# Weight preparation merged into the first feed-forward of a macaron block

**Trace summary.** How to read it: one execution, slowest core, us unless ns; L and a number is a source line. 1 busy time by engine, 2 the same in 40 slices (tenths; PEclk the granted TensorE clock), 3 DMA queues, 4 the chain that set the end, 5 groups by cost and what they waited for, 6 DMA issues and landing times. The chain is left out here.

```text
span 546.0 us, 6519 instructions; the slowest of 8 cores (527.8 to 546.0 us)
## 1 busy us (share of the span) xinstructions
PE 514.5 (94%) x2572; PEld 432.6 (79%) x2572; DVE 286.1 (52%) x441; ACT 166.6 (31%) x254; POOL 165.0 (30%) x76
## 2 busy tenths in 40 slices
PE   3795699999999999999999999999999999899997
PEld 3362588888888888888888888798888888799996
DVE  5999753231323133332233539987777421777664
ACT  1127434122212221222232341143312214364541
POOL 0784215111113103131121824202422101367550
PEclk9987678888888899999999999999999999999999
DMA  8996543401203004030022230120000005287631
GB/s 210 287 294 184 169 140 94 138 1 45 70 1 102 14 0 116 1 95 22 1 77 79 60 94 0 48 84 2 1 1 1 1 1 154 80 223 202 166 103 38
DMA packets 29374, 46.42 MB, mean 85 GB/s; under 512 B 1440, under 2 KB 18080, under 8 KB 29088
## 3 DMA queue, kind: packets, MB, share of 16 engines
q1 hardware_dynamic: 29344, 46.01, 30.1%
HBM read 40.24 MB, written 5.77 MB: 84 GB/s over the span
## 5 line engine op out<-in xcount | busy, mean ns | idle before, releaser
L778 DVE TENSOR_TENSOR ffn_hid<-ffn_silu,ffn_lin 128x512 f32<-128x512 f32 (+1 forms) x48 | 28.7, 599 | 135.2 <-PE ffn_lin L661 126.1
L633 POOL TENSOR_TENSOR ffn_wb<-raw,ffn_wb 128x1024 fp32r<-128x1024 f32 x20 | 49.1, 2460 | 126.9 <-ACT ffn_wb L728 126.9
L633 POOL TENSOR_TENSOR wb<-raw,wb 128x1024 fp32r<-128x1024 f32 x16 | 38.7, 2424 | 94.6 <-ACT wb L728 94.6
L791 DVE TENSOR_TENSOR x<-x,ffn_down 128x512 f32<-128x512 f32 x80 | 53.8, 684 | 25.3 <-PE ffn_down L683 25.3
L716 ACT ACTIVATE ffn_hid_hi<-ffn_hid 128x512 fp32r<-128x512 f32 (+1 forms) x48 | 26.9, 561 | 116.4 <-DVE ffn_hid L778 116.4
L780 DVE TENSOR_TENSOR ffn_hid_lo<-ffn_hid,ffn_hid_hi 128x512 fp32r<-128x512 f32 (+1 forms) x48 | 41.7, 869 | 30.1 <-ACT ffn_hid_hi L716 30.1
L1031 PE MATMUL mix_pj<-xt,mix_w 128*128 128x256 f32 (+1 forms) x336 | 56.2, 320 | 1.3 <-PEq L522 1.3
L711 ACT ACTIVATE ffn_silu<-ffn_gate 128x512 f32<-128x512 f32 (+1 forms) x48 | 25.0, 521 | 98.2 <-PE ffn_gate L661 98.1
L1031 PEld LDWEIGHTS mix_pj<-xt,mix_w 128*128 128x128 f32 x336 | 47.4, 190 | 5.5 <-issue 1.7
L659 PE MATMUL ffn_gate<-xt,wb 128*128 128x512 f32 (+1 forms) x96 | 36.1, 376 | 2.9 <-PEq L202 2.1
L660 PE MATMUL ffn_gate<-xt,wb 128*128 128x512 f32 (+1 forms) x96 | 36.0, 374 | 0.0
(11 more groups left out here) (136 smaller groups left out, 1082.6 us busy)
## 6 DMA issues: line engine op xcount, KB each, us to landing
raw<-in_w1g SPq DMA_DIRECT2D x16, 512.0 KB, 3.8
raw<-in_w3g SPq DMA_DIRECT2D x16, 512.0 KB, 6.2
raw<-w2p SPq DMA_DIRECT2D x16, 512.0 KB, 7.4
w2p<-fly SPq DMA_DIRECT2D x8, 512.0 KB, 4.8
fly<-in_w2t SPq DMA_DIRECT2D x3, 1024.0 KB, 11.5
x<-in_x SPq DMA_DIRECT2D x2, 1024.0 KB, 12.6
fly<-in_w2t SPq DMA_DIRECT2D x2, 512.0 KB, 5.2
wx_sb<-in_wxt SPq DMA_DIRECT2D x2, 512.0 KB, 10.3
```

The lines of the kernel that those rows point to most:

```text
L633: nc.gpsimd.tensor_tensor(w_lo[g % 2][m], raw[g % 2][m], w_hi[g % 2][m], ALU.subtract).then_inc(up_lo if m < 2 else down_lo, 1)
L778: nc.vector.tensor_tensor(hid[:, h, :], silu[:, h, :], lin[h][:, 0:width], ALU.mult).then_inc(hid_done, 1)
L791: nc.vector.tensor_tensor(xt, xt, down[t][:, :], ALU.add).then_inc(added, 1)
```

**Starting point.**

- median of 3 runs: 553.09 us (547.84 to 571.14)
- profiled execution, device time: 547.82 us
- its span, slowest core: 546.0 us
- its spans, cores 0 to 7: 528.8, 527.8, 528.8, 529.8, 545.8, 546.0, 529.3, 529.1 us
- granted TensorE clock, cores 0 to 7: 0.984, 0.986, 0.980, 0.981, 0.934, 0.937, 0.983, 0.980
- busy on the slowest core: TensorE, weight loads: 514.5 us (94%), 432.6 us (79%)
- VectorE, ScalarE, GpSimd: 286.1, 166.6, 165.0 us

**Task.**

```python
def ffn(x, W1, W2, W3):              # D = 512, H = 2048
    hidden = silu(x @ W1.T) * (x @ W3.T)
    return fwht(hidden) @ W2.T       # Walsh-Hadamard over H, over sqrt(H)

x = x + 0.5 * ffn(layernorm(x), W1, W2, W3)
xn = layernorm(x) * gamma + beta
w = sigmoid(xn @ Wx @ Ww + bw)
k, v, r = xn @ Wk, xn @ Wv, sigmoid(xn @ Wr)
# per head, over t: state = (1 - w_t) * state + k_t v_t ; y_t = r_t . state
x = x + y @ Wout
x = x + 0.5 * ffn(layernorm(x), W1, W2, W3)
```

**Modification.** The preparation and the first feed-forward become one function. Up products start as soon as the first chunk of tokens is normalized. Steps 0 to 7 hold up products only, and their hidden values are kept in spare buffers. Beside them VectorE takes W2 through four butterfly stages, a quarter at a time, TensorE multiplies each quarter by a 128x128 Hadamard matrix between up products, and ScalarE copies the result out. A quarter holds eight products of 512 columns where it held sixteen, as the fourth stage is no longer done by products. The down products run in steps 8 to 15, two or three steps' worth behind each step's up products. The first two groups of the transformed W2 stay on the chip and the others are stored and loaded again. VectorE makes the low parts of the up weights of groups 0 to 3, GpSimd those of the others and of the down weights but the first. GpSimd has no butterfly stages any more. The 22 idle products at the start are gone. The second feed-forward has a function of its own with the order of work it had.

```diff
-def prepare_weights(nc, sh, x, w1g, w3g, w2t, wxt, ww, had, ident, gamma, beta, bw, w2p, wxw, next_loaded,
-                    w2_stored, wxw_stored):
...
+def first_feed_forward(nc, sh, x_in, w1g, w3g, w2t, wxt, ww, had_in, ident_in, gamma, beta, bw, w2p, wxw, mix_in, early,
+                       mix_w, mix_split):
...
+    SEQ = [(2 * a + b, c) for a in range(NG // 2) for c in range(NC) for b in range(2)]
+    AFTER = {8: (0, 1), 9: (2, 3), 10: (4, 5), 11: (6, 7, 8), 12: (9, 10), 13: (11, 12), 14: (13,), 15: (14, 15)}
+    SLOT = (0, 1, 2, 3, 4, 5, 6, 7, 8, 0, 1, 5, 4, 0, 1, 0)
...
-    STAGES = 3
+    STAGES = 4
     NQ = 4
     DQ = D // NQ
-    QT = 4
-    HALF = NB // 2
-    PARTS = (0, 2, 1, 3)
-    IDLE_PRODUCTS = 22
+    QT = NB // NQ
+    UP_ON_DVE = 4
+    TRANSFORM_AT = {(3, 0): 0, (5, 0): 1, (6, 0): 2, (7, 1): 3}
+    FLY_HI_AT = {(2, 0): 0, (4, 0): 1, (5, 1): 2, (7, 0): 3}
+    UPS_HI_AT = {3: 2, 4: 3, 7: 4, 8: 5, 11: 6, 12: 7}
...
+        fly = [blocks(early[:, i, :]) for i in range(2)]
+        turn = blocks(early[:, 2, :])
+        fly_hi, fly_lo = blocks(eighth(3)), blocks(eighth(4))
+        wx_sb, ww_sb, wxw_sb = (early[:, i, :].rearrange("p (k d) -> p k d", d=D) for i in (5, 6, 7))
+        out_stage = blocks(wb1_f32[:, 4:6, :].rearrange("p a c -> p (a c)"))
+        slots = [(hid_hi[:, s], hid_lo[:, s]) for s in range(2)]
+        slots += [slot_of(eighth(i)) for i in (5, 6, 7)]
+        slots += [slot_of(sh.xn_r[:, :, :].rearrange("p n d -> p (n d)"))]
+        slots += [slot_of(eighth(i)) for i in (0, 2, 1)]
         mix_raw = [sh.third(sh.raw, i) for i in (0, 1, 2, 0)]
...
+            def load_quarter(q):
+                if q >= 2:
+                    sp.wait_ge(fly_lo_ready, q - 1)
+                load(fly[q % 2], w2_v[:, :, q * DQ:(q + 1) * DQ], quarter_loaded[q])
+            def store_quarter(q):
+                sp.wait_ge(copied, NQ * (q + 1))
+                staged = out_stage[:, QT:, :].rearrange("p (g h) d -> p g h d", h=HT)
+                for h in range(HT):
...
+            load(ident[:, :], ident_in, ident_loaded)
+            load_wx(1)
+            load_ups(0)
+            load_quarter(0)
+            load_ups(1)
+            for half in range(2):
+                t = slice(TPC // 2 * half, TPC // 2 * (half + 1))
+                load(x[1][:, t, :], x_v[1][:, t, :], x1_loaded[half])
+            load(had_sb[:, :], had_in, had_loaded)
+            load_quarter(1)
+            for dst, src in ((sh.gamma, gamma), (sh.beta, beta), (sh.bw, bw)):
+                load(dst[:, :], src, consts_loaded)
+            sp.wait_ge(wxw_copied, KD)
+            load(wxw, wxw_sb, wxw_stored)
+            load_ups(2)
+            load_ups(3)
+            load_quarter(2)
+            load_ups(4)
+            store_quarter(0)
+            load_quarter(3)
+            load_ups(5)
+            for q in range(1, NQ):
+                store_quarter(q)
+            for b in range(2):
+                load(w2p[b], raw[b][2], direct_stored)
+            sp.wait_ge(stage_stored, 16 * HT * NQ)
+            sp.wait_ge(direct_stored, 32)
+            load_down(2)
+            load_ups(6)
+            load_down(3)
+            load_ups(7)
+            for g in range(4, NG):
+                load_down(g)
+                if g == 5:
+                    ups_lo(sp, 6, 1)
+                    load(mix_raw[0], mix_in[0], mix_loaded[0])
+            ups_lo(sp, 7, 1)
+            for n in MIX_ORDER[1:]:
+                if n != 3:
+                    down_split(sp, 6 if n == 1 else 7)
+                else:
+                    sp.wait_ge(mix_lo, 1)
+                if n == 2:
+                    sp.wait_ge(wxw_stored, 16)
+                    sp.wait_ge(consts_loaded, 48)
...
+            up_low(5)
+            for g in (1, 2, 3):
+                down_low(g)
+            up_low(6)
+            down_low(4)
+            down_low(5)
+            up_low(7)
+            down_low(6)
             for i, n in enumerate(MIX_ORDER):
                 pool.wait_ge(mix_hi, i + 1)
                 nc.gpsimd.tensor_tensor(mix_split[n][1], mix_raw[n], mix_split[n][0], ALU.subtract).then_inc(mix_lo, 1)
+                if i == 0:
...
+            def transform(q):
+                pe.wait_ge(fly_lo_ready, q + 1)
+                if q == 0:
+                    pe.wait_ge(had_ready, 1)
+                for part in range(NQ):
+                    if q:
+                        pe.wait_ge(copied, NQ * (q - 1) + part + 1)
+                    tiles = slice(QT * part, QT * (part + 1))
+                    nc.tensor.matmul(down[part][:, :], had_r[:, :], fly_hi[:, tiles, :], start=True, stop=False)
+                    nc.tensor.matmul(down[part][:, :], had_r[:, :], fly_lo[:, tiles, :],
+                                     start=False, stop=True).then_inc(had_done, 1)
...
+            small_product(2, 1)
+            small_product(3, 1)
+            pe.wait_ge(xt_ready, TPC)
+            for n in range(STEPS):
+                if n == 2:
+                    pe.wait_ge(xt_ready, 2 * TPC)
+                for h in range(HT):
+                    up(n, h)
+                    if (n, h) == (1, 0):
+                        pe.wait_ge(wxw_copied, KD)
+                        for j in range(TPC):
+                            transposes(j, down[j], TPC + j + 1, transposed)
+                    if (n, h) in TRANSFORM_AT:
+                        transform(TRANSFORM_AT[n, h])
+                for d in AFTER.get(n, ()):
+                    if d == STEPS - 1:
+                        pe.wait_ge(silu_done, HT * STEPS)
+                        for t in range(OT):
+                            transposes(t, gate[t], 2 * TPC + t + 1, own_transposed)
+                    downs(d)
+        @block.scalar
+        def _(act):
...
+            def down_high(g):
+                b = g % 2
+                if g == 0:
+                    act.wait_ge(copied, NQ * NQ)
+                elif g == 1:
+                    act.wait_ge(copied, NQ * NQ)
+                    act.wait_ge(stage_stored, 16 * HT * NQ)
+                else:
+                    last_use = max(n for n in range(STEPS) if SEQ[n][0] == g - 2)
+                    act.wait_ge(down_done, TPC * (last_use + 1))
+                    act.wait_ge(down_loaded[b], 16 * (g // 2))
+                nc.scalar.activation(w_hi[b][2], raw[b][2], ACT.Copy).then_inc(downs_hi, 1)
...
+            def copy_out(q):
+                scale = 0.5 / H ** 0.5
+                cols = slice(q * DQ, (q + 1) * DQ)
+                act.wait_ge(had_done, NQ * q + 1)
+                first = down[0][:, :].rearrange("p (g h d) -> p g h d", g=2, h=HT)
+                nc.scalar.activation(raw[0][2][:, :, cols], first[:, 0], ACT.Copy, scale=scale)
+                nc.scalar.activation(raw[1][2][:, :, cols], first[:, 1], ACT.Copy, scale=scale).then_inc(copied, 1)
+                if q:
+                    act.wait_ge(stage_stored, 16 * HT * q)
+                for part in range(1, NQ):
+                    act.wait_ge(had_done, NQ * q + part + 1)
+                    nc.scalar.activation(out_stage[:, QT * part:QT * (part + 1), :], down[part][:, :].rearrange(
+                        "p (n d) -> p n d", d=DQ), ACT.Copy, scale=scale).then_inc(copied, 1)
...
+            def fly_on(q, *stages):
+                src_dst = (fly[q % 2], turn)
+                for s in stages:
+                    if s == 0:
+                        dve.wait_ge(quarter_loaded[q], 16)
+                    if s or q:
+                        dve.wait_ge(flown, 2 * (STAGES * q + s))
+                    src, dst = (src_dst[(s + i) % 2].rearrange("p (n two h) d -> p n two (h d)", two=2, h=1 << s)
+                                for i in range(2))
+                    for i in range(2):
+                        nc.vector.tensor_tensor(dst[:, :, i], src[:, :, 0], src[:, :, 1],
+                                                (ALU.add, ALU.subtract)[i]).then_inc(flown, 1)
+            def fly_low(q):
+                dve.wait_ge(fly_hi_ready, q + 1)
+                if q:
+                    dve.wait_ge(had_done, NQ * q)
+                nc.vector.tensor_tensor(fly_lo, fly[q % 2], fly_hi, ALU.subtract).then_inc(fly_lo_ready, 1)
...
+            up_low(0, 0)
+            for j in range(TPC):
+                transposed_low(nc, dve, sh.xt[:, 0], first_bank[j], j, xt_hi_ready, j + 1).then_inc(xt_ready, 1)
+            up_low(0, 1)
+            fly_on(0, 0, 1)
+            up_low(1, 0)
+            up_low(1, 1)
+            hidden_tile(0, 0)
+            norm = Norm(nc, dve, ln_step, count, sh)
+            for j in range(TPC):
+                if j % 2 == 0:
+                    dve.wait_ge(x1_loaded[j // 2], 16)
...
+            fly_on(0, 2, 3)
+            hidden_tile(2, 0)
+            fly_on(1, 0)
+            hidden_tile(2, 1)
+            fly_low(0)
+            fly_on(1, 1)
+            hidden_tile(3, 0)
+            up_low(2, 0)
```

(194 more changed lines are left out.)

577 lines of the change are left out of this document (244 added, 333 removed).

**After the run.** Faster: a run takes 5.8% less time than it did.

The changed kernel takes 519.08 us (median of 9 executions, 518.31 to 564.25), the kernel before 553.14 us (10 executions, 547.84 to 588.17). The ratio is 0.9421, with a 95% interval of 0.9345 to 0.9497, and leaves disturbed executions out. The profiled execution took 519.0 us; its cores span 515.1 to 517.2 us, all at a mean granted clock of 0.941 or 0.942.

What follows compares the result with a forecast made beforehand. It took TensorE to bound the kernel after 67.5 us and VectorE before. 42 us saved, less 7, 3 and 10, plus some 3 that vanish, gives 25; 553 less 25 is 528. Predicted 527 us, range 505 to 543.

Steps and rivals of the forecast that it cites:

- The start: Before the first up product: tokens and weights land near 18 us, up products start near 25, about 42 us earlier.
- The transform back on TensorE's path: Among the up products: 32 transform products return to TensorE's path and cost 7 us.
- VectorE paces the first eight steps: Steps 0 to 7: VectorE needs 107 us against TensorE's 95; the order hides part, 10 us charged.
- The butterfly passes: VectorE's work on W2 in the first eight steps: 32 passes at about 1.25 us, 40 us.
- the waits for the copies: VectorE waiting for ScalarE's copy: about 0.7 us in each of 16 hidden tiles, 11 us.
- the other four terms: VectorE in the first eight steps: low parts 10 us, up splits 10, hidden tiles 24, second normalization 12.
- a slow clock after the idle start: TensorE after its idle start: some slow clock adds about 3 us.
- clock and waits that vanish: A gain of some 3 us added to the 22 us left after the charges; no place in the kernel named.
- The low clock of cores 4 and 5: Clock of these two cores: stays as it is under the change; no size given.
- The way to the other side: VectorE's passes stay at 1.9 us (25 more), last quarter reaches down products late (15 to 20): about 566 us; slower 0.03.

**Why the prediction was right, and where its terms were off.**

The main cause is that TensorE's up products begin 42.6 us earlier. In the kernel before TensorE was busy for 40.8 of the first 67.5 us, but with idle products, the product of Wx and Ww, transposes and the transform of W2, and with no up product; the last part of this time it mostly waited while VectorE and GpSimd prepared W2. In the changed kernel, on a core at full clock, the first up product starts at 24.95 us. Core 1 of the kernel before, in the two windows that are not shown above (busy us and instructions of TensorE, weight loads, VectorE, ScalarE and GpSimd, then the clock, the DMA share and GB/s):

```profile
20.00:40.00 20.00, 19.94 (x60) 11.13 (x58) 20.00 (x17) 4.18 (x6) 16.31 (x5) 0.97 0.98 301
...
60.00:67.50 7.50, 5.40 (x22) 4.21 (x21) 3.96 (x9) 3.60 (x7) 0.00 (x0) 0.84 0.49 184
```

When the same changed kernel was made to finish all four quarters of W2 before the first up product, that product started at 78.55 us, 11.0 us later than in the kernel before, and the span was 11.2 us longer than before, although TensorE's savings of work were kept. Between this run and the changed kernel, on cores without the stretch at 0.81, only the order differs, and it is worth 40.8 us (539.0 less 498.2). Less work has a part too: the transform takes 32 products where it took 64, and at the 0.204 us that a further one cost beside the up products, these are some 6.5 us of the 29.6 that the kernel gained, an estimate.

- **The start, said to be near 25 us and 42 us earlier:** right. 24.95 us at full clock, 27.70 on a core with the low clock. What sets it is not what was said, though, the landing of tokens and weights near 18 us and then their normalization. With the products of Wx and Ww taken from the front, the transposes ran from 15.84 us and the first up product at 22.16; in the changed kernel these products hold TensorE until 24.95. That the two come out 3 us apart is luck.
- **The transform back on TensorE's path, 7 us:** right. With the transform products made three times, 64 more, the stretch from the first up product to the mixing grew by 13.1 us, 0.204 us each; the kernel's own 32 are worth 6.5 to 7.3 us.
- **10 us because VectorE paces the first eight steps, 107 us of its work against 95 of TensorE's:** the step that failed. At full clock VectorE was busy 85.5 us in these steps and waited 11.2 us for ScalarE's copies, 97 in all, and TensorE was busy 97.5. The butterfly passes (39.9 us) and the waits for the copies came out as said; the other four terms were 1 to 2 us too high each, and neighbouring instructions of VectorE overlap by some 4 us in all. So nothing was left over for VectorE to pace. TensorE waited 4.3 us for it at full clock, which is the order of the work, and 0.4 us at the low clock. With 16 of the 32 passes left out, 20 us of VectorE's work, only 2.5 us came back. With 16 passes more, 18.3 us were lost. VectorE just fits beside TensorE, so the cost of its work as it stands is about 4 us, not 10. The window of the first eight steps on that core, in the columns above, and what VectorE waited for in it (engine, line, releaser, us in total, times, longest):

```profile
24.95:126.80 101.85, 97.49 (x435) 79.86 (x434) 85.50 (x104) 44.43 (x69) 6.43 (x2) 1.00 0.43 120
...
DVE mix_w L683 <- ACT mix_w L571: 7.0, 10, 0.7
...
DVE ffn_hid_lo L683 <- ACT ffn_hid_hi L571: 2.8, 4, 0.7
DVE xn_r L683 <- ACT xn_r L571: 1.4, 2, 0.7
```

- **3 us for a slow clock after the idle start:** not there. TensorE is busy with the Wx and Ww products from 8.3 us, and on cores without the low stretch the granted clock stays at 1.00 through the first up products. Where these products were moved behind the first up products, the clock did start low, 0.54 to 0.60 from 22 to 26 us. The 3 us of "clock and waits that vanish" on the other side had no row behind them either; the two cancelled, which is luck.
- **The low clock of cores 4 and 5, said to stay as it is:** wrong as stated. In the first profile of the changed kernel all eight cores had a mean granted clock near 0.942; on core 1 it was 0.81, between the two levels of 1.2 and 2.4 GHz, from about 20 to 181 us. It costs 19.1 us up to the mixing (322.35 against 303.25 us). Two things keep this from spoiling the forecast: the time is that of the slowest core, and all seven executions of the kernel before that were taken beside the changed one have cores with a low stretch too. The kernel before spans 545 to 547 us on such cores and the changed one 515 to 518.
- **The way to the other side, butterfly passes at 1.9 us and the last quarter late:** neither came. Passes took 1.29 us on average, and no wait of TensorE for the reloaded down weights stands in the trace at full clock. The 25 us that the slow passes were said to cost are 21 by the forecast's own figures, 32 times 0.65.

At full clock the sum is 42.6 earlier, less 7.3 for the transform, 4.3 for VectorE and 1.3 not attributed (12.83 - 7.26 - 4.3, rounded), less 0.2 in the rest: 29.6 us, which is 527.8 less 498.2. On cores with one low stretch it is about 30. The forecast had 25. The medians differ by 34 us. The kernel before also has executions with cores at 551 us (clock 0.93), two of seven where they were looked at core by core, with times of 553.0 and 553.4 us, and its median of 553.1 lies there; why these cores take longer than 547 us, and with it the last 4 of the 34 us, was not tried.

The Trainium skill, "GPSIMD Engine Reference", section "1. Specifications", says that GpSimd shares its SBUF interfaces with VectorE and that instructions of VectorE with two SBUF inputs contend there. The traces agree. In the kernel before, on core 1, two passes beside a GpSimd stage took 4.51 us, and passes while GpSimd was idle 1.23 us each; the mean of 1924 ns is a mixture of the two kinds. In the changed kernel GpSimd is idle beside nearly all of them, and the mean is 1288 ns; the two that met a GpSimd subtraction took 4.54 us.

```profile
22.40 4.51 DVE L256 TENSOR_TENSOR other<-fly 128x1024 f32<-128x1024 f32 x2
...
50.63 1.23 DVE L256 TENSOR_TENSOR other<-fly 128x1024 f32<-128x1024 f32 x1
```

**What to carry to other kernels.**

When a preparation leaves the bottleneck engine idle, look for the part of the main work that doesn't depend on what is prepared, and start it; the gain is the distance that the first such instruction moves, less what the preparation then takes from that engine. To price the side engine, adding up its work is not enough: when two engines are nearly in balance, small errors of the sum decide whether anything is left over. Here 16 passes less were worth 2.5 us, while 16 more cost 18.3 of their 19.5, a quarter of it because TensorE's clock fell to the low level behind the longer waits. And compare cores of the same granted clock before comparing anything else: core 1 of the two first profiles differed by 10.6 us of span, and cores of equal clock by 30.

**What the runs showed of the hardware.**

- The granted clock of 0.81 comes and goes by pairs of cores, over many executions, and differs by chip. On one chip no core had it, neither in the kernel before nor in the changed kernel with passes or transform products added, with the same dense products in the first 20 us as elsewhere (the changed kernel as it is was not run there); on another, cores 6 and 7 were low, in many short pieces where a trace shows them, and cores 0 to 3 not, in most executions of the kernel before and in the kernel with the small products moved; on a third, the pairs changed from one execution to the next. Each long stretch costs about 18 us of span here: the changed kernel spans 496 to 501 us with none, 515 to 518 with one (mean clock 0.942) and 532 to 534 with two (0.887).
- A long stretch lasted about 160 us in each of three cases read from the traces: from 20 to 181 us on core 1 of the changed kernel, from 27 to 187 on core 5 of the kernel before, and a second one from 298 to 458 on a core of the changed kernel with two. At 181 us the clock of core 1 rose to 1.00 again while TensorE went on without a gap. What starts a stretch stays open.
- The Trainium skill, "TensorE: Matmul & The Clock Gate", section "Seeing it yourself", describes a peak-current limiter that takes a whole die to 13/16 of the clock and holds it there while the load lasts. The level agrees, 0.81, and it is the one thing by which the stretch here is taken for that limiter. The extent does not: in one execution cores 0 and 1 had it and cores 2 and 3 of the same die stood at 1.00, and it ended near 180 us under load. The measurement decides.
- Whether the change makes the low stretch more frequent stays open. On the chip where both kernels ran with changing pairs it was on 34 of 56 cores over seven executions of the kernel before, and on 32 of 40 over five of the changed kernel. In twelve further executions of the changed kernel, on record with the result, it was on 88 of 96 cores, but the kernel before was looked at core by core only once there, with two of eight.
